# Load order, chunk order and the lag of the last stage in an eight-core adaLN block with decayed attention

### What does this kernel compute?

```python
mod = (silu(c) @ wmod).reshape(8, 6, 1, -1)        # sa, ca, ga, sb, cb, gb
h = layernorm(x) * (1 + ca) + sa
q, k, v = h @ W_q.T, h @ W_k.T, h @ W_v.T          # 16 heads
attn = (q @ k^T) * decay / 8                       # decay[t, s] = gamma_h ** (t - s) for t >= s, else 0
y = attn @ v
y = groupnorm(y, per head, over time and features) * gn_weight + gn_bias
x = x + ga * (y @ W_o.T)
h = layernorm(x) * (1 + cb) + sb
s = h @ Win + bin_                                 # 64 features
g = einsum(relu(s[..., None] * W1 + b1), W2) + b2  # 16 inner per feature
x = x + gb * (g @ Wout + bout)
```

### Which lines change?

SyncE loads the first four x chunks, then the modulation columns, then the weights, with nothing in between. The tables `qtab` and `ktab` are no longer loaded: ScalarE computes them with Exp from one row of indices. The first block's `hT` is transposed by PE matmuls against an identity into PSUM, and ScalarE, in place of DVE, applies the modulation for every block. V groups run one chunk ahead of the scores; in the second and third block the last chunk takes the first two Q groups of the next block in their place. The statistics of the next x chunks move from the Q groups to the K groups (for the second block into the first block's chunks), the normalisation of the next block moves between the chunks' evacuations on ScalarE, and the statistics of `y` move to the chunks. In the last stage the FFN's last product runs two pairs behind the projection and its first one pair behind, the eight relus are split around the next pair's square root, and the group norm's affine of blocks 1 to 3 runs on GpSimd. The diff, cut:

```diff
     lg = np.log(GAMMAS)[head]
     tl = np.arange(512)
-    qtab = np.exp(lg[:, :, None] * tl).reshape(128, 4096)
-    ktab = np.exp(-lg[:, :, None] * tl).reshape(128, 4096)
...
 
             v.memset(epst[:], 1e-5).then_inc(S["v_eps"], 1)
-            for _ in range(4):
-                gemv()
             for c in range(4):
                 x_stats(c, 0)
                 x_stats(c, 1)
                 gemv()
+            x_rho(0)
+            for _ in range(4):
+                gemv()
             v.wait_ge(S["v_mod"], 8)
             v.tensor_scalar_add(ca1[:], modc[:, 8:16], 1.0).then_inc(S["v_ca"], 1)
-            x_rho(0)
             for _ in range(8):
                 gemv()
-            v.wait_ge(S["v_mod"], 16)
-            v.wait_ge(S["v_ca"], 1)
-            for dc in range(8):
-                h_affine(0, dc)
-
-            v.wait_ge(S["d_tab"], 48)
...
             for b in range(NB):
                 for jj in range(8):
                     q_evac(b, jj)
-                    if b < 3:
-                        x_stats(4 * (b + 1) + jj // 2, jj % 2)
-                    else:
+                    if b == 3 or (b >= 1 and jj >= 3):
                         gemv()
                 for jj in range(8):
                     k_evac(b, jj)
-                    if jj == 1 and b < 3:
-                        x_rho(b + 1)
-                    if b == 0:
-                        gemv()
-                    else:
-                        y_stats(jj, b - 1)
+                    if b in (1, 2):
+                        x_stats(4 * (b + 1) + jj // 2, jj % 2)
+                if b in (1, 2):
+                    x_rho(b + 1)
                 if b == 2:
                     v.wait_ge(S["v_mod"], 32)
                     gate(0, 16)
@@ -302,19 +294,23 @@
                 for ci in range(4):
                     c = 4 * b + ci
                     s_evac(c, 0)
-                    if b < 3 and ci == 3:
-                        for dc in range(4, 8):
-                            h_affine(b + 1, dc)
+                    if b >= 1 and ci < 3:
+                        for jj in range(3 * ci, min(3 * ci + 2, 8)):
+                            y_stats(jj, b - 1)
                     s_evac(c, 1)
-                    if b == 0:
-                        gemv()
-                    if b in (1, 2):
-                        gemv()
-                        if ci < 2:
+                    if b >= 1 and ci < 2:
+                        y_stats(3 * ci + 2, b - 1)
+                    if b == 0 and ci in (1, 2):
+                        for i in range(4 * ci, 4 * ci + 4):
+                            x_stats(4 + (i - 4) // 2, i % 2)
+                    if b == 0 and ci == 2:
+                        x_rho(1)
+                    if b == 0 and ci == 3:
+                        for _ in range(4):
                             gemv()
-                    if b < 3 and ci == 2:
-                        for dc in range(4):
-                            h_affine(b + 1, dc)
+                    if b in (1, 2) and ci >= 2:
+                        for _ in range(ci):
+                            gemv()
                     if b == 3 and ci == 0:
 
...
+            for p in range(NP + 2):
                 if p < NP:
                     x2_half(2 * p, 0)
                     x2_half(2 * p, 1)
-                if 3 <= p:
-                    final(2 * (p - 3))
+                if 1 <= p <= NP:
+                    x2_rho(p - 1)
                 if p < NP:
                     x2_half(2 * p + 1, 0)
-                if 3 <= p:
-                    final(2 * (p - 3) + 1)
+                if p >= 2:
+                    final(2 * p - 4)
                 if p < NP:
                     x2_half(2 * p + 1, 1)
                     v.wait_ge(S["v_bn"], nbn[0])
                     for c in (2 * p, 2 * p + 1):
                         v.bn_aggr(mv[:, 2 * c:2 * c + 2], bst[:, 12 * (c % 8):12 * (c % 8) + 12]
                                   ).then_inc(S["v_ag"], 1)
-                    if p < 6:
-                        lo = 512 * (p // 2 + 1)
-                        for jj in range(4 * (p % 2), 4 * (p % 2) + 4):
-                            y_affine(lo, lo + 512, jj)
-                    v.wait_ge(S["a_sd"], 4 + p + 1)
-                    v.reciprocal(rho[:, 2 * p:2 * p + 2], sd[:, 2 * p:2 * p + 2]
-                                 ).then_inc(S["v_rec"], 1)
-                    v.wait_ge(S["v_rec"], 4 + p + 1)
-                    mean = mv[:].rearrange("p (c s) -> p c s", s=2)[:, 2 * p:2 * p + 2, 0]
-                    v.scalar_tensor_tensor(nb[:, 2 * p:2 * p + 2], mean, -1.0,
-                                           rho[:, 2 * p:2 * p + 2], ALU.mult, ALU.mult
-                                           ).then_inc(S["v_rho"], 1)
+                if p >= 2:
+                    final(2 * p - 3)
...
         @block.sync
         def _(s):
             s.dma_start(sil[:], crow_d[:, :].to_broadcast((128, D))).then_inc(S["d_c"], 16)
+            for c in range(4):
+                s.dma_start(xt[c][:], x_d[128 * c:128 * (c + 1), :]).then_inc(S[f"d_xs{c}"], 16)
             for i in range(16):
                 if i >= NM:
                     s.wait_ge(S["v_mod"], i - NM + 1)
                 k = MOD_ORDER[i]
                 s.dma_start(mst[i % NM][:], wm_d[:, 1024 * k:1024 * (k + 1)]
                             ).then_inc(S[f"d_m{i % NM}"], 16)
+            for i in range(24):
+                if i >= 8:
+                    s.wait_ge(S["a_w"], i - 7)
+                src = (wq_d, wk_d, wv_d)[i // 8][:, 1024 * (i % 8):1024 * (i % 8 + 1)]
+                s.dma_start(wst[i % 8], src).then_inc(S[f"d_w{i % 8}"], 16)
 
             def h_transpose(b, i):
                 if i == 0 and b >= 2:
@@ -449,14 +452,6 @@
                 s.wait_ge(S["a_xn"], 4 * b + i + 1)
                 dst = hT[b % 2][:].rearrange("p (d t) -> p d t", d=8)[:, :, 128 * i:128 * (i + 1)]
                 s.dma_start_transpose(dst, xn[i][:]).then_inc(S[f"d_h{b % 2}"], 16)
-
-            for i in range(4):
-                h_transpose(0, i)
-            for i in range(24):
-                if i >= 8:
-                    s.wait_ge(S["a_w"], i - 7)
-                src = (wq_d, wk_d, wv_d)[i // 8][:, 1024 * (i % 8):1024 * (i % 8 + 1)]
-                s.dma_start(wst[i % 8], src).then_inc(S[f"d_w{i % 8}"], 16)
...
+            t.wait_ge(S["d_ident"], 16)
+            for i in range(4):
+                t.wait_ge(S["a_xn"], i + 1)
+                for dc in range(8):
+                    o = 512 * (dc % 2) + 128 * i
+                    mm = t.transpose(pH[dc // 2][:, o:o + 128], xn[i][:, 128 * dc:128 * (dc + 1)],
+                                     ident)
+            mm.then_inc(S["t_hT"], 1)
+
             for b in range(NB):
-                for r in range(8):
+                for r in range(2 if b >= 2 else 0, 8):
                     group(b, 0, r)
                 for r in range(8):
                     group(b, 1, r)
+                group(b, 2, 0)
+                group(b, 2, 1)
                 for ci in range(4):
                     c = 4 * b + ci
+
                     scores(c, 0)
-                    group(b, 2, 2 * ci)
+                    if ci < 3:
+                        group(b, 2, 2 * ci + 2)
+                    elif b in (1, 2):
+                        group(b + 1, 0, 0)
                     scores(c, 1)
-                    group(b, 2, 2 * ci + 1)
+                    if ci < 3:
+                        group(b, 2, 2 * ci + 3)
+                    elif b in (1, 2):
+                        group(b + 1, 0, 1)
                     attend(c)
...
+                if n == 1:
+                    t.wait_ge(S["v_gn"], 11)
                 if n == 0:
-                    t.wait_ge(S["v_b1"], 2)
-                if hf == 0 and c % 4 == 0:
-                    t.wait_ge(S["v_y"], 8 * (c // 4 + 1))
+                    t.wait_ge(S["v_b1"], 1)
+                if hf == 0 and c % 4 == 0 and c > 0:
+                    t.wait_ge(S["g_y"], 8 * (c // 4))
                 for jj in range(8):
                     if c == 0 and hf == 0:
                         t.wait_ge(S["g_wo"], jj + 1)
+                        t.wait_ge(S["v_y"], jj + 1)
...
-            for p in range(NP + 3):
+            for p in range(NP + 2):
                 if p < NP:
                     oproj(2 * p, 0)
-                if p >= 3:
-                    ffn_g(p - 3)
-                if p < NP:
                     oproj(2 * p, 1)
-                if p >= 3:
-                    ffn_out(p - 3, 0)
-                if 2 <= p < NP + 2:
-                    ffn_s(p - 2)
+                if p >= 2:
+                    ffn_g(p - 2)
                 if p < NP:
                     oproj(2 * p + 1, 0)
-                if p >= 3:
-                    ffn_out(p - 3, 1)
+                if p >= 2:
+                    ffn_out(p - 2, 0)
                 if p < NP:
                     oproj(2 * p + 1, 1)
```

(232 more changed lines are left out.)

62 lines of the change are left out of this document (18 added, 44 removed).

### Where does the old version spend its time?

The page is one execution under the profiler, slowest core; times in us unless marked ns, Lnnn a source line. Parts: engine busy times, 40 slices in busy tenths (PEclk is TensorE's granted clock), DMA queues, the critical chain, the costliest instruction groups (busy, mean ns, idle before and its releaser), DMA issues.

```text
span 494.5 us, 6728 instructions; the slowest of 8 cores (473.1 to 494.5 us)
## 1 busy us (share of the span) xinstructions
PE 318.1 (64%) x2194; PEld 150.9 (31%) x2194; DVE 287.0 (58%) x559; ACT 146.5 (30%) x223; POOL 60.5 (12%) x90
## 2 busy tenths in 40 slices
PE   0000249508069998959961979988476959768563
PEld 0000113203035444524430434444332424334231
DVE  1468218129038688657870649877858575657432
ACT  1004243255114132410310330024102455525542
POOL 4000030004000001200000001557301000000000
PEclk9999987958669999979995889999768898889855
DMA  8999999999982128940299675594406486643433
GB/s 207 326 324 270 239 314 339 316 288 226 308 138 86 44 43 107 276 152 22 44 33 113 77 186 148 167 222 124 172 3 173 126 209 171 206 135 111 134 131 136
DMA packets 72237, 84.63 MB, mean 171 GB/s; under 512 B 54970, under 2 KB 54986, under 8 KB 71948
## 3 DMA queue, kind: packets, MB, share of 16 engines
q1 hardware_dynamic: 61420, 44.07, 38.4%
q0 software_dynamic: 10784, 40.13, 27.7%
HBM read 63.21 MB, written 8.40 MB: 145 GB/s over the span
## 4 chain that ended last, share of the span: by engine, by line
PE 42%; DMA 28%; DVE 13%; issue 8%; ACT 5%; SPq 3%; DVEq 0%; ACTq 0%
PE pA L523 17%; PE pA L528 9%; DMA ktm<-kT 8%; PE pA L629 7%; DMA mst<-wm 6%; DMA ybf<-wv 5%; DMA ybf<-wk 4%; DMA hT<-xn 3%; SPq L451 3%; DVE ybf L373 2%; DVE scr L183 2%; PE pS L546 2%; PE pS L641 2%; DMA ybf<-wq 2%; PE pY L572 1%
## 5 line engine op out<-in xcount | busy, mean ns | idle before, releaser
L523 PE MATMUL pA<-hT,wq_sb 128*128 128x512 bf16 x256 | 60.9, 401 | 65.6 <-ACT wq_sb L710 58.6
L183 DVE SCALAR_TENSOR_TENSOR scr<-mst,sil 128x1024 bf16<-128x1024 f32 x48 | 58.5, 1219 | 22.4 <-DMA mst<-wm 20.7
L238 DVE TENSOR_TENSOR stl<-pS,mask 128x512 bf16<-128x512 f32 x64 | 41.2, 685 | 51.9 <-PE pS L546 51.5
L523 PE MATMUL pA<-hT,wk_sb 128*128 128x512 bf16 x256 | 57.9, 387 | 17.4 <-DVE kT L227 17.4
L528 PE MATMUL pA<-wv_sb,hT 128*128 128x512 bf16 x256 | 67.3, 410 | 0.0
L629 PE MATMUL pA<-wq_sb,ybf 128*128 128x512 bf16 x192 | 53.9, 437 | 17.7 <-DVE ybf L373 11.7
L523 PEld LDWEIGHTS pA<-hT,wq_sb 128*128 128x128 bf16 x256 | 25.9, 102 | 98.8 <-issue 72.5
L732 ACT CAST vtm<-pA 128x512 bf16<-128x512 f32 x32 | 18.8, 586 | 106.7 <-PE pA L528 106.7
L791 POOL DMA_DIRECT2D mst<-wm x32 | 16.9, 528 | 217.8 <-DVE scr L183 217.8
L523 PEld LDWEIGHTS pA<-hT,wk_sb 128*128 128x128 bf16 x256 | 25.4, 99 | 49.2 <-issue 20.3
L217 DVE SCALAR_TENSOR_TENSOR qT<-pA,csts,qtab 128x512 bf16<-128x512 f32 x32 | 23.9, 748 | 22.8 <-PE pA L523 22.4
(11 more groups left out here) (86 smaller groups left out, 361.2 us busy)
## 6 DMA issues: line engine op xcount, KB each, us to landing
xt<-x POOLq DMA_DIRECT2D x32, 512.0 KB, 7.3
mst<-wm POOLq DMA_DIRECT2D x32, 512.0 KB, 10.2
mst<-wm SPq DMA_DIRECT2D x16, 512.0 KB, 12.4
ybf<-wq SPq DMA_DIRECT2D x8, 512.0 KB, 10.1
ybf<-wk SPq DMA_DIRECT2D x8, 512.0 KB, 20.2
ybf<-wv SPq DMA_DIRECT2D x8, 512.0 KB, 21.4
qtab<-wo POOLq DMA_DIRECT2D x8, 512.0 KB, 4.5
out<-wk_sb SPq DMA_DIRECT2D x8, 512.0 KB, 2.9
```

What stands on the lines that cost most here:

```text
L183: v.scalar_tensor_tensor(scr[:], mst[i % NM][:], 1.0, sil[:], ALU.mult, ALU.mult, accum_out=modc[:, k:k + 1]).then_inc(S["v_mod"], 1)
L238: v.tensor_mul(stl[c % 2][:, o:o + 512], pS[gg][:], mask[:]).then_inc(S["v_S"], 1)
L523: mm = t.matmul(pA[n % 3][:], w[:, 1024 * r + 128 * dc:1024 * r + 128 * (dc + 1)], hb_[:, 512 * dc:512 * (dc + 1)], start=(dc == 0), stop= ...
```

### How long did it take before?

| what | value |
|---|---|
| median of 3 runs (range) | 503.04 us (500.25 to 505.43) |
| profiled execution: its own time, its span | 496.3 us, 494.5 us |
| PE, DVE, ACT, POOL busy over the span | 318.1, 287.0, 146.5, 60.5 us |
| stretch 119 to 161 us (first block's chunks): PE busy, DMA share | 25.2 us, 0.77 |
| stretch 161 to 222 us (second block): PE, DVE busy | 53.5, 42.5 us |
| stretch 222 to 295 us (third block): PE, DVE busy | 55.5, 43.9 us |
| stretch 295 to 347 us (fourth block): PE, DVE busy | 49.3, 41.9 us |
| stretch 347 to 361 us (group norm): PE, DVE busy | 4.5, 11.6 us |
| stretch 361 to 394 us (last stage, first pairs): PE, DVE busy | 28.5, 19.6 us |

### Did it help?

Slower: a run takes 4.6% more time than it did.

The changed kernel takes 522.3 us (median of 4 runs, 521.85 to 523.73) against 502.4 us for the kernel before: ratio 1.046, 95% interval 1.040 to 1.053. It is slower, where 424 us was forecast. The profiled execution has a span of 520.6 us on core 0.

What follows compares the result with a forecast made beforehand. Until 161 us the kernel was taken as bound by its loads. Start minus 43, blocks minus 25 and last stage minus 13 sum to minus 81 of 503, about 422; predicted 424 us, between 403 and 452.

Steps and rivals of the forecast that it cites:

- The start: Up to the second block's beginning: with fewer loads ahead, it begins near 118 us, not 161, minus 43 us.
- The count of the bytes: Before the chunks: 2 MB of x, 8 of modulation, 12 of weights at 280 to 293 GB/s, about 78 us.
- about 10 us of new gap: Before the second block: its normalisation, moved behind the first block's chunks, opens a gap of about 10 us.
- a chunk phase of 28 us: First block: four chunks take 28 us, from 24 of the fourth block's 52 us and two V groups ahead.
- The 19 us on K in its third block: Kernel before, third block: 19 us lost to k transposes sharing the queues with those of the next block.
- The blocks: Second to fourth block: 55, 55 and 51 us in place of 61, 73 and 52, minus 25 us.
- V chunks one ahead cover the transposes: Blocks: the new order lets V chunks cover the k transposes' loss, part of the minus 25 us.
- later transposes avoid a collision: Blocks: the next block's transposes, issued later, no longer share queues with k's; part of the minus 25 us.
- The last stage: Loop over pairs and its tail: a lag of two pairs shortens the cycle and the tail, minus 13 us.
- six pairs of about 13 us: Last stage: new cycle of relus' first half, statistics, normalisation, transposes, first FFN product, about 13 us against 14.2.
- a tail shorter by 8 us: End of the last stage: the tail of 29 us becomes 8 us shorter.
- The prediction's story for a slower kernel: ScalarE holds up V copies 20 us a block; last stage 17 us a pair; about 515 us; slower 0.03.

### Why was the prediction wrong?

**The main cause.** The change finishes the first block's Q and K 41 us earlier, but it starts GpSimd's loads of the next x chunks and modulation columns at the moments when PE depends on DMA transposes, and the transposes then land 13 to 32 us after their issue in place of 3. Three waits come of it: PE stands 17.8 us for K's transposes in the first block and 22.6 us for the second block's rows (hT), and at the end of the second block 18.5 us of the chain go to the third block's rows. With the same bytes, and those loads only started after the transposes had landed, the three waits are gone and the kernel took 462.6 us, 0.933 of the time before (0.928 to 0.937), in place of 1.046. That is 0.113 of the time before, about 57 us, nearly three times the measured loss.

**The start: 43 us forecast, none obtained.** The count of the bytes was right: Q and K ended at 78 us, at 119 before. The failing step was "about 10 us of new gap" behind a chunk phase of 28 us, after which the second block was to begin near 118 us: it priced the transposes of K and of the second block's rows as if nothing else were in the queues. GpSimd's nine loads of 512 KB were issued at 82 to 95 us, the four transposes of K between 78 and 114; they landed at 118.4 us, and PE was without work for 17.8 us. The same happened at 137 to 147 us with eight loads and the second block's transposes: PE idle for 22.6 us. The second block began at 162 us. With the loads held it began at 120, within 2 us of the forecast, so it was not the new gap that was wrong but the load beside it. The trace before had it in view: its transposes of K took 20 us in the first block and those of hT 17 in the second, with GpSimd's loads started beside both. Pieces of its chain, then of its GpSimd queue:

```profile
119.41 20.35 DMA ktm<-kT
196.47 16.83 DMA hT<-xn
...
119.75 2.08 POOL L785 DMA_DIRECT2D xt<-x  x4
196.35 2.08 POOL L785 DMA_DIRECT2D xt<-x  x4
```

I read such waits as a matter of order among the transposes alone. The 19 us on K in its third block, on which the forecast for the blocks rested, is another case: no more than two loads of GpSimd were started in that stretch.

By the Trainium skill, page "DMA: Bandwidth & Descriptors", section "Queues, rings and completion order", each DMA engine goes round the queues that have work, a packet at a time. The traces agree in direction: the longest K transpose took 32.5 us from issue to landing in the changed kernel and 10.9 us with the loads held, the shortest 3.1 us in both. No run here shows how the turns are shared.

**The blocks: 25 us forecast, 22 us lost.** The step that failed said that V chunks one ahead cover the transposes and that later transposes avoid a collision. One V pair is 3.5 us of PE work; the waits on hT at the ends of the second and third block were 18.5 and 14.1 us on the chain, and columns loaded late cost another 9.9 us in the fourth. The first of these is GpSimd's loads: it is gone when they are held. The second is not: with the loads held there were 17.0 us in its place. Normalising earlier in the second and third block gave 1.041 (1.031 to 1.051), no measurable gain: the waits only went to the transposes of K.

Holding the loads does not make the block phase what was forecast, either. From the second block's start to the last statistics of `y` it takes 192 us (120 to 312) in that kernel, against 186 before and 161 forecast. So against the kernel before what the held loads give is the start; in the blocks the new order has a price. One part shows in the timeline of DVE: the statistics of `y` of earlier blocks moved from the K groups into the chunks. From the end of K in the fourth block to the last statistics the kernel before took 24.3 us (322.98 to 347.29), the changed one 29.8 (340.4 to 370.2); there DVE is busy without a break from 344.3 to 364.8 us, 5.2 us of it with the moved statistics; beside them the scaling of the FFN's first weights took 5.9 us in place of 3.7. No run moved the statistics back alone, so that they are the reason is not shown. Another part is the wait of 12 to 17 us in the third block, on hT on some cores and on the columns on others. It stays with GpSimd's loads held and with the core's own two gate stores kept back as well; then hT was late on cores 1, 3, 5 and 7, during the stores of cores 0, 2, 4 and 6. What it comes from stays open; the neighbouring core's stores fit, untested. With an eighth of the bytes in GpSimd's loads, too, the changed kernel stayed behind the one before (0.943 against 0.909).

**The last stage: 13 us forecast, none obtained.** The forecast was six pairs of about 13 us in place of 14.2 and a tail shorter by 8 us (which makes 15, not 13). The cycle was nearly right, 12.6 to 15.0 us a pair. What it was set against was wrong: 14.2 us a pair holds for the last five pairs of the kernel before only, and its first three took 33 us together, since a longer lag leaves the first pairs without FFN work. With the shorter lag the full cycle begins a pair earlier. From the first projection to the last normalisation the stage went from 105.0 us (361.4 to 466.4) to 109.9 (386.6 to 496.5), and the tail behind it from 28.1 to 24.1 us. In that stretch PE waits 13.0 us for the transposed rows, 8.6 of them in the first pair, where the kernel before has no such wait. The chain of the changed kernel in the first pair (L494 issues the transpose, L659 is the FFN's first product):

```profile
399.42 1.25 ACT xn L832
400.73 1.27 SPq L494
402.10 6.69 DMA hT<-xn
409.03 1.87 PE pS L659 x8
```

With the last stage of before put back into the changed kernel the ratio was 1.031 (1.020 to 1.043), against 1.046 (1.040 to 1.053).

**The way to the other side.** The prediction's story for a slower kernel had ScalarE wait for late transposes with the V copies behind it, and priced it at 515 us. That happened: ScalarE stood 19.2, 15.4 and 10.7 us on hT at the three boundaries. It was given 0.03, because nothing in the sum asked what else would be in the queues then. What the runs add is why the transposes were late. The GpSimd affine, the other half of that story, cost little: PE never waited for its 24 pieces of 0.78 us, though DVE's own eight beside them took 5.8 us in place of 2.7.

What stays open: whether the kernel before would gain as much from held loads (it was only run with an eighth of the bytes, 0.909), and what makes the third block's transfers late.

### What carries over to other kernels?

A transfer that an engine waits for has the price of its landing beside whatever else will be in the queues at that moment, not its price alone; so when a change moves work earlier, list what the other queues will start in the same stretch, and let prefetches that are not urgent start on the landing of the urgent transfer rather than on the first free buffer. A stage whose first rounds run without part of its work has no single time per round; compare it from its first to its last event. Before small work is moved to another phase, look whether the engine has time there.

### What did the runs show of the hardware beyond that?

The same affine on DVE (128x512 bf16, in place) takes twice as long while GpSimd runs its own copy of it. DVE's pieces by line, of the kernel before and then of the changed one, where all eight ran beside GpSimd's:

```profile
L373 DVE TENSOR_SCALAR ybf<-ybf,ga_a,ga_b 128x512 bf16<-128x512 bf16 x32 | 10.6, 399 | 0.1
```

```profile
L908 POOL TENSOR_SCALAR ybf<-ybf,ga_a,ga_b 128x512 bf16<-128x512 bf16 x24 | 18.6, 781 | 11.5 <-DVE ga_b L366 11.1
...
L371 DVE TENSOR_SCALAR ybf<-ybf,ga_a,ga_b 128x512 bf16<-128x512 bf16 x8 | 5.8, 796 | 0.1
```

The columns are count, busy us, mean ns of one, and idle time before. The eight pieces stand right before the first projection, so about 3 us of the group norm's end went there. The Trainium skill, page "SBUF — State Buffer", section "SBUF: two separate sides", says that GpSimd and a DVE instruction in a two-port mode share a pair of ports, which one of them holds for a whole instruction while the other waits. No trace shows DVE's mode; the times agree in direction, 796 ns against 399, but not in full: eight pieces of each engine took 6.4 us together (380.7 to 387.1 us), and one after the other eight of 399 ns and eight of GpSimd's 0.76 us (two without DVE's affine beside them took 1.52 us) would be 9.3.

Two stores of 1024 single numbers (4 KB each) kept SyncE waiting for 12.7 us in the kernel before, 20.0 us in the changed one and 21.0 us with held loads:

```profile
SPq L479 <- DMA grow<-gav: 12.7, 1, 12.7
```

```profile
SPq L474 <- DMA grow<-gav: 20.0, 1, 20.0
```
